# Edge attention of a graph layer: score pass, softmax and weighted sum made into one pass with a running maximum

**Profile.** The page is one execution under the profiler, slowest core; times in us unless marked ns, Lnnn a source line. Parts: engine busy times, 40 slices in busy tenths (PEclk is TensorE's granted clock), DMA queues, the critical chain, the costliest instruction groups (busy, mean ns, idle before and its releaser), DMA issues. The chain is left out here.

```text
span 4716.3 us, 62555 instructions
## 1 busy us (share of the span) xinstructions
PE 3724.3 (79%) x16522; PEld 2595.4 (55%) x16524; DVE 2596.9 (55%) x5243; ACT 1144.7 (24%) x2812; POOL 1071.2 (23%) x1007
## 2 busy tenths in 40 slices
PE   0188886677888847787865963998999899599999
PEld 0155553333444424444433223888888789589988
DVE  9787777887999966666668023343234221422221
ACT  0000002554555533343321321111111000212111
POOL 0000000005777767777744000000000000000000
PEclk9999998999999989999988986999999999799999
DMA  3110000336777756666631006557557555300100
GB/s 122 48 58 27 27 27 27 149 136 198 210 210 209 208 122 174 174 186 179 181 86 33 0 31 226 148 178 251 177 161 241 181 151 157 115 28 31 39 24 22
DMA packets 263450, 584.30 MB, mean 124 GB/s; under 512 B 32389, under 2 KB 127749, under 8 KB 261783
## 3 DMA queue, kind: packets, MB, share of 16 engines
q1 hardware_dynamic: 189079, 339.26, 22.1%
q0 software_dynamic: 74240, 243.33, 18.4%
HBM read 468.90 MB, written 113.56 MB: 124 GB/s over the span
## 5 line engine op out<-in xcount | busy, mean ns | idle before, releaser
L1825 PE MATMUL psA<-adj,x_hi 125*128 125x500 f32 (+1 forms) x2100 | 775.2, 369 | 134.0 <-DMA adj<-adj_d 133.6
L1825 PE MATMUL psA<-adj,x_lo 125*128 125x500 f32 (+1 forms) x2100 | 772.2, 368 | 0.0
L1123 PE MATMUL att_ps<-att_msg,att_oh 128*125 128x512 f32 x928 | 457.4, 615 | 191.0 <-DVE acc L1141 150.3
L920 POOL DMA_INDIRECT att_rows<-v_d,att_index x464 | 542.4, 1169 | 146.7 <-issue 134.7
L920 POOL DMA_INDIRECT krows<-k_d,landeddex x464 | 439.0, 946 | 481.3 <-issue 458.7
L992 PE MATMUL psQ<-acc,ohT 125*128 x928 | 457.3, 615 | 83.9 <-DVE prod L1006 78.2
L1825 PEld LDWEIGHTS psA<-adj,x_hi 125*128 125x128 f32 x2100 | 398.7, 190 | 185.2 <-DMA adj<-adj_d 136.5
L1103 DVE TENSOR_TENSOR att_msg<-att_rows,e 128x1024 f32<-128x1024 f32 x232 | 284.8, 1227 | 270.5 <-DMA att_rows<-v_d,att_index 270.2
L1825 PEld LDWEIGHTS psA<-adj,x_lo 125*128 125x128 f32 x2100 | 398.9, 190 | 46.3
L1919 DVE TENSOR_TENSOR z_lo<-psA,z_hi 128x500 fp32r<-128x500 f32 (+1 forms) x84 | 46.4, 615 | 601.6 <-ACT z_hi L1873 601.6
L1123 PEld LDWEIGHTS att_ps<-att_msg,att_oh 128*125 128x125 f32 x928 | 156.2, 188 | 319.3 <-issue 182.5
(11 more groups left out here) (390 smaller groups left out, 6938.3 us busy)
## 6 DMA issues: line engine op xcount, KB each, us to landing
adj<-adj_d SPq DMA_DIRECT2D x300, 250.0 KB, 2.7
adj<-adj_d SPq DMA_DIRECT2D x225, 188.0 KB, 2.4
adj_d<-slab SPq DMA_DIRECT2D x4, 6250.0 KB, 17.1
adj_d<-slab SPq DMA_DIRECT2D x3, 4700.0 KB, 15.8
member<-key_d SPq DMA_DIRECT2D x8, 1664.0 KB, 19.6
hi_d<-st_hi SPq DMA_DIRECT2D x50, 256.0 KB, 2.0
lo_d<-st_lo SPq DMA_DIRECT2D x50, 256.0 KB, 2.3
x_hi<-hi_d SPq DMA_DIRECT2D x10, 1280.0 KB, 10.3
```

Source lines behind the costliest of these rows:

```text
L920: nc.gpsimd.indirect_dma_start(buf[:, u % RING, h * D:(h + 1) * D], None, rows_d, bass.IndirectOffsetOnAxis(ap=index[:, u // RING, col:col ...
L1123: t = nc.tensor.matmul(ps[0:T, b, 0:D], oh[:, b, h, :], rhs, start=(h == 0), stop=(h == 1))
L1825: t = nc.tensor.matmul(psA[:, f, 0:w], xs[k][0:T, s, f * P:(f + 1) * P], ring[0:T, n % AR, 0:w], start=(s == 0 and k == 0), stop=(s == NT ...
```

**Timings so far.**

| what | value |
| --- | --- |
| time, median of 3 runs | 4715.24 us (4711.92 to 4731.34) |
| the profiled execution's own time | 4718.18 us |
| its span in the profile | 4716.3 us |
| TensorE matmul busy | 3724.3 us (79%) |
| VectorE busy | 2596.9 us (55%) |
| ScalarE busy | 1144.7 us (24%) |
| GpSimd busy | 1071.2 us (23%) |
| score pass, first index copy to last reduction | 1087.4 to 1682.9 us |
| mask, maximum, exponential | 1684.3 to 1707.8 us |
| weighted sum, first index copy to last addition | 1708.6 to 2403.0 us |

**Reference program.**

```python
K = (x @ Wk + bk).reshape(-1, H, DK)          # H = 8 heads of 64
Q = (x @ Wq + bq).reshape(-1, H, DK)
V = (x @ Wv + bv).reshape(-1, H, DV)
senders, receivers = (edge_index[0], edge_index[1])
att = jnp.einsum('mhd,mhd->mh', Q[receivers], K[senders]) / np.sqrt(DK).astype(np.float32)
att = jnp.exp(att + 3.0 - att.max())
ssum = jax.ops.segment_sum(att, receivers, num_segments=N)
denom = ssum[receivers]
att = jnp.where(denom == 0, 0.0, att / jnp.where(denom == 0, 1.0, denom))
msg = att[..., None] * V[senders]
agg = jax.ops.segment_sum(msg, receivers, num_segments=N)
return agg.reshape(-1, H * DV) @ Wff + bff
```

**Modification.** K and V are written to one tensor `kv_d` with rows of 1,024 values. One function, `attention`, replaces the three stages. It goes over the same 232 steps, in slots: in slot n the engines make the one-hot matrices and gather ahead, TensorE spreads Q for step n, VectorE multiplies and reduces step n, and weighs step n-4 and adds step n-5. The gathered K and V share a ring of eight steps; the product overwrites K's half in place, the weighted V overwrites V's half.

Every four steps the maximum is brought up to date: VectorE masks the four steps' scores and takes each partition's maximum, TensorE transposes it, VectorE reduces it and takes the larger of it and the maximum so far, TensorE spreads the result over the partitions, and ScalarE makes the shift, the exponential of the four steps' scores and the factor `alpha` between the last shift and this one. The first addition of each four multiplies what is in `acc` by `alpha`; the sum of weights is added apart from the rows. ScalarE notes each tile's last shift in `rescale`, from which the division afterwards brings all tiles to the final maximum. Of the diff, functions that only go away are cut to their heads.

```diff
...
-RING = 4
+MAC = 4
...
-STAGE = 2
-AHEAD = 2 * RING
-SCAT = 26
+AHEAD = 2 * MAC
...
-    k_d, v_d = dram("k_d", [N, D]), dram("v_d", [N, D])
+    kv_d = dram("kv_d", [N, 2 * D])
...
-        landed = [whole.enter_context(nc.semaphore(f"landed{r}")) for r in range(RING)]
+        landed = [whole.enter_context(nc.semaphore(f"landed{r}")) for r in range(U)]
...
-        e9 = gb("e9", [P, SC * (H + 1)])
+        q = gb("q", [P, NT * D])
+        project(nc, sb_in, ident, eps, x, q, Wq, bq, Wk, bk, Wv, bv, kv_d, pos, edge_src, edge_dst,
+                slot_src, slot_dst)
+        adjacency(nc, sb_in, ident, slot_src, slot_dst, bucket, adj_d)
         acc = gb("acc", [P, NT * AW])
-        project(nc, sb_in, ident, eps, x, acc, e9, Wq, bq, Wk, bk, Wv, bv, k_d, v_d,
-                pos, edge_src, edge_dst, slot_src, slot_dst)
-        adjacency(nc, sb_in, ident, slot_src, slot_dst, bucket, adj_d)
-        score_pass(nc, sb_in, ident, iota_t, slot_src, slot_dst, step_tile, e9, acc, k_d, landed)
-        softmax_weights(nc, sb_in, slot_dst, e9, acc)
-        aggregate(nc, sb_in, "att", iota_t, slot_src, slot_dst, step_tile, v_d, acc, e9, landed)
-        after_attention(nc, sb_in, ident, eps, x, Wff, bff, nibble_w, acc, dis, x2_d, g_d)
+        rescale = gb("rescale", [P, NT])
+        attention(nc, sb_in, ident, iota_t, slot_src, slot_dst, step_tile, q, acc, rescale, kv_d, landed)
+        after_attention(nc, sb_in, ident, eps, x, Wff, bff, nibble_w, acc, rescale, q, dis, x2_d, g_d)
...
+def steps(eng, tail, slot):
+
+    for u in range(U):
+        slot(0, u)
+    with eng.Fori(0, NS - 2 * U + 1, U) as i:
+        for u in range(U, 2 * U):
+            slot(i, u)
+    for n in range(NS, NS + tail):
+        slot(0, n)
+
+
+def live(i, u):
+
+    return not isinstance(i, int) or 0 <= i + u < NS
+
+
+def macro(i, u):
+
+    return i // MAC + u // MAC
+
+
+def attention(nc, sb_in, ident, iota_t, slot_src, slot_dst, step_tile, q, acc, rescale, kv_d, landed):
+
+    NM = NS // MAC
+    SCALE = DH ** -0.5
+    LOW = -1e30
+    HALF = NT // 2 * AW
+    with phase(nc, landed, 32 * NS // U) as sem, ExitStack() as ph:
         sb = sb_in(ph)
+        index = sb("t_index", [P, 2, 2 * MAC], U32)
+        kv = sb("t_kv", [P, U, 2, 2 * D])
+        off = sb("t_off", [P, 2, 2, T])
+        oh = sb("t_oh", [P, U, 2, T])
+        ohT = sb("t_ohT", [P, 2, 2 * P])
+        e = sb("t_e", [P, U * 2, H + 1])
+        empty = sb("t_empty", [P, SC])
+        one = sb("t_one", [1, P])
+        top = sb("t_top", [P, 2])
+        here = sb("t_here", [1, 2])
+        run = sb("t_run", [1, 2])
+        shift = sb("t_shift", [P, 2])
+        alpha = sb("t_alpha", [P, 2])
+        final = sb("t_final", [P, 1])
+        psQ = ph.enter_context(nc.psum_tensor("t_psQ", [P, 2, 2, D], F32))
+        psA = ph.enter_context(nc.psum_tensor("t_psA", [P, 2, D], F32))
+        psE = ph.enter_context(nc.psum_tensor("t_psE", [P, 512], F32))
+        psT = ph.enter_context(nc.psum_tensor("t_psT", [P, 512], F32))
...
         block = ph.enter_context(nc.Block())
 
         @block.gpsimd
         def _(pool):
+            def gather(i, u):
+                if u % MAC == 0:
+                    pool.wait_ge(index_ready, macro(i, u) + 1)
+                    pool.sem_inc(turn, 1)
+                if not isinstance(i, int) or i + u >= U:
+                    pool.wait_ge(summed, i + u - U + 1)
+                    pool.sem_inc(turn, 1)
+                for h in range(2):
+                    col = 2 * (u % MAC) + h
+                    nc.gpsimd.indirect_dma_start(
+                        kv[:, u % U, h, :], None, kv_d,
+                        bass.IndirectOffsetOnAxis(ap=index[:, u // MAC % 2, col:col + 1], axis=0)
+                    ).then_inc(landed[u % U], 16)
+                if isinstance(i, int) and i + u == U - 1:
+                    nc.gpsimd.memset(acc[:, HALF:NT * AW], 0.0).then_inc(cleared, 1)
+
+            steps(pool, 0, gather)
 
         @block.scalar
         def _(act):
+            def stage(i, u):
+                nc.scalar.copy(index[:, u // MAC % 2, :], slot_src[:, bass.ds((i + u) * 2, 2 * MAC)]
+                               ).then_inc(index_ready, 1)
+
+            def turn_onehots(i, u):
+                act.wait_ge(ohT_psum, i + u + 1)
+                if not isinstance(i, int) or i + u >= 2:
+                    act.wait_ge(q_ready, i + u - 1)
+                nc.scalar.copy(ohT[0:T, u % 2, :], psT[0:T, 0:2 * P]).then_inc(ohT_ready, 1)
+
+            def hots(i, u):
+                act.wait_ge(off_ready, i + u + 1)
+                if not isinstance(i, int) or i + u >= U:
+                    act.wait_ge(summed, i + u - U + 1)
+                nc.scalar.activation(oh[:, u % U], off[:, u % 2], ACT.Relu, scale=-1.0, bias=1.0).then_inc(oh_ready, 1)
+
+            def weights(i, u):
+                m, b = macro(i, u), u // MAC % 2
+                act.wait_ge(spread, m + 1)
+                nc.scalar.mul(shift[:, b:b + 1], psT[:, 256:257], -SCALE).then_inc(shift_ready, 1)
+                act.wait_ge(shift_ready, m + 1)
+                w = e[:, 2 * MAC * b:2 * MAC * (b + 1), 0:H]
+                nc.scalar.activation(w, w, ACT.Exp, bias=shift[:, b:b + 1], scale=SCALE)
+                nc.scalar.activation(alpha[:, b:b + 1], shift[:, 1 - b:2 - b], ACT.Exp, bias=shift[:, b:b + 1],
+                                     scale=-1.0).then_inc(w_ready, 1)
+
+            def note_shift(i, u):
+                b = u // MAC % 2
+                tile = act.value_load(step_tile[0:1, bass.ds(i + u, 1)], min_val=0, max_val=NT - 1)
+                if not isinstance(i, int) or i + u:
+                    act.wait_ge(noted, i + u)
+                nc.scalar.copy(rescale[:, bass.ds(tile, 1)], shift[:, b:b + 1]).then_inc(noted, 1)
+
+            def slot(i, u):
+                if u % MAC == 1 and live(i, u - MAC - 1):
+                    weights(i, u - MAC - 1)
+                if u % MAC == 0 and live(i, u + MAC):
+                    if not isinstance(i, int) or i + u:
+                        act.wait_ge(prod, i + u)
+                    stage(i, u + MAC)
+                if live(i, u + 2):
+                    distances(nc, off, iota_t, slot_dst, i + u + 2, u % 2).then_inc(off_ready, 1)
+                if live(i, u + 1):
+                    turn_onehots(i, u + 1)
+                if live(i, u + 2):
+                    hots(i, u + 2)
+                if live(i, u - 5):
+                    note_shift(i, u - 5)
+
+            stage(0, 0)
             for b in range(2):
                 distances(nc, off, iota_t, slot_dst, b, b).then_inc(off_ready, 1)
+                hots(0, b)
             turn_onehots(0, 0)
+            act.wait_ge(cleared, 2)
+            steps(act, 5, slot)
+            act.wait_ge(final_ready, 1)
+            act.wait_ge(noted, NS)
+            nc.scalar.activation(rescale[:], rescale[:], ACT.Exp, bias=final[:], scale=-1.0)
 
         @block.tensor
         def _(pe):
+            def transposes(i, u):
+                pe.wait_ge(oh_ready, i + u + 1)
+                if not isinstance(i, int) or i + u:
+                    pe.wait_ge(ohT_ready, i + u)
                 for h in range(2):
+                    t = nc.tensor.transpose(psT[0:T, h * P:(h + 1) * P], oh[:, u % U, h, :], ident[:])
                 t.then_inc(ohT_psum, 1)
 
+            def expand(i, u):
+                tile = pe.value_load(step_tile[0:1, bass.ds(i + u, 1)], min_val=0, max_val=NT - 1)
+                pe.wait_ge(ohT_ready, i + u + 1)
+                if not isinstance(i, int) or i + u >= 2:
+                    pe.wait_ge(prod, i + u - 1)
+                for h in range(2):
+                    t = nc.tensor.matmul(psQ[:, u % 2, h, :], ohT[0:T, u % 2, h * P:(h + 1) * P],
+                                         q[0:T, bass.ds(tile * D, D)], start=True, stop=True)
+                t.then_inc(q_ready, 1)
+
+            def turn_top(i, u):
+                b = u // MAC % 2
+                pe.wait_ge(top_ready, macro(i, u) + 1)
+                if not isinstance(i, int) or i + u - 1 > 0:
+                    pe.wait_ge(added, i + u - 1)
+                nc.tensor.transpose(psE[0:1, 128:256], top[:, b:b + 1], ident[:]).then_inc(topT, 1)
+
+            def spread_top(i, u):
+                b = u // MAC % 2
+                pe.wait_ge(run_ready, macro(i, u) + 1)
+                pe.wait_ge(ohT_ready, i + u + MAC + 2 if live(i, u + MAC + 1) else NS + 1)
+                nc.tensor.matmul(psT[:, 256:257], one[:], run[:, b:b + 1], start=True, stop=True).then_inc(spread, 1)
+
+            def total(i, u):
+                pe.wait_ge(msg_ready, i + u + 1)
+                if not isinstance(i, int) or i + u >= 2:
+                    pe.wait_ge(added, i + u - 1)
+                for h in range(2):
+                    nc.tensor.matmul(psA[0:T, u % 2, :], oh[:, u % U, h, :], kv[:, u % U, h, D:2 * D],
+                                     start=(h == 0), stop=(h == 1))
```

(198 more changed lines are left out.)

106 lines of the change are left out of this document (removed).

**Effect.** Change in run time: -2.6%.

The changed kernel takes 4597.49 us (median of 4 runs, 4587.6 to 4607.54) where the kernel before takes 4720.05 us beside it: a ratio of 0.9739, 95% interval 0.9708 to 0.977. The profiled execution took 4587.6 us, the fastest of the four.

A forecast was written before the change was run, and what follows sets the result against it. VectorE, TensorE just beneath, was to bound the pass: 4.9 + 0.25 = 5.15 us a step, 1,195 us for 232 steps, plus 40 us: 1,235 us, 80 us less. Kernel forecast 4,638 us, range 4,575 to 4,720 us.

The forecast's parts named there:

- one pass overlaps what stood in line: Whole change: one pass of 1,235 us overlaps three stages that ran one behind another in 1,316 us, 80 us less.
- VectorE's work, with TensorE just beneath, is the floor of the single pass: Single pass: VectorE needs 4.9 us a step, TensorE 4.43 us.
- GpSimd sets the weighted sum: Old weighted sum: GpSimd's gathers set the pace, 527.90 of 665 us busy, 2.95 us a step.
- VectorE sets the score pass: Old score pass: VectorE sets the pace, busy 184.41 of 200 us, 2.48 us a step.
- VectorE's work adds up to 4.9 us a step: Single pass: 4.35 us long operations, 0.2 split sum of weights, 0.2 mask and maximum, 0.15 between operations.
- 0.15 us of gaps: Single pass: time between VectorE's operations, 0.15 us added to each step.
- the chain of the maximum costs 1 us of waiting and 0.8 us of work in four steps: Running maximum, 58 rounds: 1 us wait each, 0.25 us a step; mask and maximum work 0.2 us a step.
- The sum of 5.15 us a step: Single pass: 4.9 us of VectorE plus 0.25 us of chain wait, 1,195 us for 232 steps.
- the gathers hide under the pass: Single pass: GpSimd's halved gathers take 2.5 us in a step of 5.15 us.
- 40 us go to clearing, filling and draining: Ends of the single pass: some 40 us for clearing before the first step, filling, and five draining steps.

**Why the prediction was right, and where some of its steps were not.**

The direction held and the time lies in the range: 4,638 us was forecast with a range of 4,575 to 4,720 us, and 4,597 us were measured. The gain was forecast as 80 us and came out as 123 us. That the time came so near is partly luck, since two errors in the sum of a step work against each other, and the forecast's reason for the gain, that one pass overlaps what stood in line, is not what the runs show.

**The main cause.** The change is faster because it issues half as many gathers. Before, GpSimd set the pace of both passes. In the score pass a gather took 0.946 us with 0.30 us to the next, so two made 2.49 us, and the step took 2.48 us (durations at least, median and most; then one gather in the timeline of the kernel before):

```profile
L920 POOL DMA_INDIRECT krows<-k_d,landeddex x401: 942/946/955, 1149.1 to 1649.3; - x134
```

```profile
1245.34 0.95 POOL L920 DMA_INDIRECT krows<-k_d,landeddex  x1 [0.30 <-issue]
```

In the weighted sum, where some gathers are held up, the step took 2.95 us. A block of 128 rows of K and V together needs one gather where two were needed. Two runs show it. With K and V gathered apart inside the new single pass, for the same bytes, the kernel took 4697.9 us, 0.4% under the kernel before, and GpSimd was occupied 98% of the time. With the two old passes kept and half their gathers issued for the same bytes, the kernel took 4485.2 us, 229 us less than before, with no overlap of the passes at all; that run left out half of the senders, so it is a measure of the bound and no kernel to use. The number of gathers and the number of gathered rows were halved together, and no run parts the two.

**Where the rest of the 229 us went.** The single pass without the running maximum took 4402.7 us, 82 us less than the two passes with half their gathers, so overlap and the dropped softmax stage are worth some 80 us once the gathers are halved. The running maximum takes 189 us back (312 us under the kernel before without it, 123 us with it). It has 58 rounds through VectorE, TensorE and ScalarE at 3.2 us each, 0.86 us of them work on VectorE and 2.1 us VectorE's waits.

**Step by step.**

- That one pass gains because it overlaps what stood in line: not with the old number of gathers, where the single pass saved 17 us. That VectorE's work, with TensorE just beneath, is the floor of the single pass: right; without the running maximum the step took 4.24 us with VectorE busy 493.55 and TensorE 498.09 of 500 us.
- That GpSimd sets the weighted sum: right. With half the gathers its step fell from 2.95 to 2.21 us.
- That VectorE sets the score pass, because it was busy 184 of 200 us: wrong. With half the gathers the step fell from 2.48 to 2.26 us with VectorE at 399.93 of 400 us. 92% busy was an engine kept waiting a little at each step by one that issues without pause. GpSimd's row showed it only as 76% busy, since the 0.30 us between gathers is not counted as busy. The forecast didn't rest on this step, as it summed VectorE's work either way.
- That VectorE's work adds up to 4.9 us a step: too high. In the changed kernel, at 5.0 us a step, VectorE is busy 4.41 us, and without the chain 4.18 us (493.55 us over 118 steps). The durations were summed rightly: 4.75 us forecast and 4.77 us in the changed kernel's trace. But the records of successive operations overlap, by 0.36 us a step, where 0.15 us of gaps had been added. The kernel before showed it already: multiply and reduction last 1.22 + 1.21 us, yet VectorE was busy only 184.41/80.5 = 2.29 us a step.
- That the chain of the maximum costs 1 us of waiting and 0.8 us of work in four steps: too low by 1.4 us. Without it the single pass is 185 us shorter, 3.2 us a round. Two things were not seen. TensorE turned the lane maximum only behind an addition of an earlier step, since both use one PSUM bank; and behind the chain the next spread of Q came late as well, so VectorE waited twice a round. With the turned maximum in another bank, and with it TensorE's wait for that addition and a wait for the running maximum gone, the kernel took 4531.0 us and VectorE's wait for the factor fell from 61.9 to 16.0 us.
- The sum of 5.15 us a step came near the measured 5.0 us by luck: VectorE's work was 0.5 us a step too high and the chain 0.35 us too low.
- That the gathers hide under the pass: right, but more was at stake than said. In the changed kernel GpSimd is busy 2.38 us of 5.0, and VectorE waits 0.7 us for rows in the whole pass. With K and V gathered apart, four gathers a step, they did not hide: the step took 5.4 us.
- That 40 us go to clearing, filling and draining: about right; the pass of 1,191 us less 232 steps of 5.0 us leaves 31 us.

On the shared bank the Trainium skill, "PSUM — Partial Sum Buffer", section "PSUM bank collisions raise a hardware error", says that two engines must be kept apart by semaphores per bank and quadrant, whatever their addresses. No run here shows a collision; the kernel's waits do what the page asks, and with the small result in another bank the pass was 55 us shorter.

**What to carry to other kernels.**

An engine that issues gathers back to back can be the bound at 76% busy: add the issue time between its instructions (0.30 us here), and count gathers before bytes, because an undisturbed gather of 128 rows took the same 0.94 to 0.95 us with 2 KB and with 4 KB rows. When an engine's work is summed, take its busy time a step and not the sum of durations, whose records can overlap. When passes are merged, ask which engine each pass was waiting for and what the merge does to that engine's count; here the overlap alone, with the gathers still apart, was worth 17 us. A dependency that makes a round through three engines costs its waits on the full engine, so price it from the order of instructions on each engine, and look for waits that come only from a small result sharing a PSUM bank with other sums.

**What the runs showed of the hardware.**

A gather on GpSimd is held up while VectorE multiplies two SBUF tensors. In the changed kernel's timeline:

```profile
1408.01 1.22 DVE L1129 TENSOR_TENSOR t_kv<-t_kv,t_e 128x1024 f32<-128x1024 f32 x1
1408.13 1.90 POOL L954 DMA_INDIRECT t_kv<-kv_d,t_index  x1 [1.24 <-PE t_psE L1070]
...
1410.34 0.94 POOL L954 DMA_INDIRECT t_kv<-kv_d,t_index  x1 [0.30 <-issue]
```

The gather that began within the weighing took 1.90 us and ended 0.80 us after it; the next took 0.94 us. From 1200 to 2200 us half of the gathers began within a weighing: they took 1.46 us on the mean and all ended 0.79 to 0.82 us after it, the other half took 0.94 us. In the old weighted sum 176 of 451 gathers between 1725 and 2390 us ended 0.80 to 0.83 us after a weighing in the same way; those that began in its first 0.04 us, or after 1.04 of its 1.23 us, took 0.95 us. The multiplication by PSUM and the reduction, with one SBUF input, held up none: in the score pass every gather between 1149 and 1649 us took 0.942 to 0.955 us. This is why the weighted sum took 2.95 us a step before and the score pass 2.48 us: the mean gather took 1.169 us there, and two with 0.30 us to the next make 2.94 us. The Trainium skill, "SBUF — State Buffer", section "SBUF: two separate sides", says that VectorE and GpSimd share a pair of ports as an exclusive lock, and that a VectorE operation with two SBUF inputs takes it against a GpSimd operation that reads SBUF; the trace agrees.

VectorE can be held up by GpSimd too. Before, VectorE made the mask of empty slots while GpSimd cleared `acc` (first fence, timeline of the kernel before); after, it did so with GpSimd idle (second fence, timeline of the changed kernel):

```profile
1684.31 10.95 POOL L1048 MEMSET acc<- 128x13025 f32 x1 [13.99 <-SPq L1026]
...
1684.36 11.16 DVE L1039 TENSOR_SCALAR empty<-slot_dst 128x464 f32<-128x464 f32 x1 [1.47 <-PEq L110]
...
1703.77 0.38 POOL L1050 PARTITION_ALL_REDUCE top<-most  x1 [8.51 <-DVE most L1042]
```

```profile
1088.96 0.40 DVE L1166 TENSOR_SCALAR t_empty<-slot_dst 128x464 f32<-128x464 f32 x1 [8.04 <-PEq L108]
```

The same operation on 464 values took 11.16 us beside the clearing, ending 0.26 us after it (11.16 us again in the two passes with half the gathers), and 0.40 us alone: 10.8 us of wait. Without it the old softmax stage of 24 us could have lost at most 8.5 us, because its maximum over partitions (at 1703.77 us) stands on GpSimd behind the clearing, which ends at 1695.26 us. No run moved the clearing alone, and that this wait is the same lock is not shown.
